# Weighted sums with 128 rows and 32 stationary columns, and another order of the opening, in a gated cross-attention and expert kernel

**Profile.** The page is one execution under the profiler, slowest core; times in us unless marked ns, Lnnn a source line. Parts: engine busy times, 40 slices in busy tenths (PEclk is TensorE's granted clock), DMA queues, the critical chain, the costliest instruction groups (busy, mean ns, idle before and its releaser), DMA issues.

```text
span 101.7 us, 2804 instructions; the slowest of 8 cores (99.6 to 101.7 us)
## 1 busy us (share of the span) xinstructions
PE 91.8 (90%) x1145; PEld 82.7 (81%) x1145; DVE 59.1 (58%) x136; ACT 52.2 (51%) x95; POOL 47.4 (47%) x70
## 2 busy tenths in 40 slices
PE   6666899899979999999999999999995999999970
PEld 3254699588969999999999989989894789999860
DVE  3014690974798592785654753014635499785991
ACT  1331556798285676585566634965000562575610
POOL 5025935214046520599996009974932000266840
PEclk9995555999999999999999999999999999999999
DMA  0779968697400000000000000000000000000002
GB/s 2 149 138 380 380 181 185 201 228 191 134 0 6 0 3 6 0 3 6 3 0 0 6 0 0 6 0 0 0 0 0 6 0 0 0 0 6 0 0 103
DMA packets 2892, 5.92 MB, mean 58 GB/s; under 512 B 320, under 2 KB 1216, under 8 KB 2880
## 3 DMA queue, kind: packets, MB, share of 16 engines
q1 hardware_dynamic: 2448, 5.38, 18.0%
q10 hardware_dynamic: 432, 0.37, 2.1%
HBM read 5.48 MB, written 0.26 MB: 56 GB/s over the span
## 4 chain that ended last, share of the span: by engine, by line
PE 71%; DVE 10%; DMA 7%; ACT 3%; issue 3%; POOL 1%; DVEq 1%; ACTq 0%
PE ring_banks L516 28%; PE ring_banks L495 13%; DMA xc_s<-in_xc 7%; PE ring_banks L503 4%; PE ring_banks L431 3%; DVE nmax L937 2%; PE ring_banks L469 2%; PE ring_banks L447 2%; PE ring_banks L617 2%; PE ring_banks L481 2%; PE ring_banks L620 2%; PE ring_banks L465 2%; PE ring_banks L618 2%; DVE g L1078 1%; DVE hs L1068 1%
## 5 line engine op out<-in xcount | busy, mean ns | idle before, releaser
L516 PEld LDWEIGHTS ring_banks<-u,ex 64*128 64x128 f32 x512 | 30.3, 188 | 1.7 <-PE ring_banks L516 0.4
L516 PE MATMUL ring_banks<-u,ex 64*128 64x65 f32 x512 | 30.9, 271 | 0.1
L937 DVE TENSOR_REDUCE nmax<-ring_banks 128x4 fp32r<-128x1024 f32 x16 | 19.4, 1223 | 12.2 <-PE ring_banks L469 9.3
L760 ACT ACTIVATE ex<-ring_banks 128x1024 f32<-128x1024 f32 x16 | 16.3, 1023 | 8.3 <-PE ring_banks L503 8.3
L1183 POOL TENSOR_TENSOR w_lo<-w_raw,w_hi 128x768 fp32r<-128x768 f32 x9 | 16.4, 1831 | 6.3 <-ACT w_hi L772 6.2
L1262 POOL TENSOR_TENSOR x<-x,ys 128x256 f32<-128x256 f32 x7 | 5.1, 735 | 9.7 <-ACT ys L868 9.4
L1173 POOL TENSOR_TENSOR cl<-xc_s,ch 128x256 fp32r<-128x256 f32 x4 | 3.0, 738 | 12.8 <-ACT ch L716 12.8
L495 PE MATMUL ring_banks<-xh,kh 64*128 64x256 f32 x64 | 8.3, 336 | 0.0
L751 ACT ACTIVATE mx<-ring_banks 97x256 fp32r<-97x256 f32 x10 | 3.8, 384 | 7.3 <-PE ring_banks L481 7.3
L772 ACT ACTIVATE w_hi<-w_raw 128x768 fp32r<-128x768 f32 x9 | 7.4, 838 | 0.0
L495 PE MATMUL ring_banks<-xh,kl 64*128 64x256 f32 x64 | 6.9, 295 | 0.0
(11 more groups left out here) (130 smaller groups left out, 203.8 us busy)
## 6 DMA issues: line engine op xcount, KB each, us to landing
w_raw<-in_w_all SPq DMA_DIRECT2D x9, 384.0 KB, 4.1
xc_s<-in_xc SPq DMA_DIRECT2D x1, 512.0 KB, 8.9
xc_s<-in_xc ACTq DMA_DIRECT2D x2, 128.0 KB, 6.0
wqk_s<-in_wqk SPq DMA_DIRECT2D x2, 128.0 KB, 5.3
wvo_s<-in_wvo SPq DMA_DIRECT2D x1, 256.0 KB, 7.7
xc_s<-in_xc SPq DMA_DIRECT2D x1, 256.0 KB, 8.1
xr<-in_xres SPq DMA_DIRECT2D x1, 256.0 KB, 9.2
out<-x SPq DMA_DIRECT2D x2, 128.0 KB, 1.9
```

Source lines behind the costliest of these rows:

```text
L516: mm = pe.matmul(sum_units(d)[:, g, JB * (k % 2) + ib, :], ex[d % 4][rows, g, jb, P * ib:P * ib + P], u[b % 2][rows, jb, 2 * k + g, :], st ...
L760: act.activation(ex[d % 4][:, :, :, :].rearrange("j g b i -> j g (b i)"), ring_of("P", d), ACT.Exp).then_inc(exp_done, 1)
L937: dve.tensor_reduce(columns, ring_of("S", s).rearrange("i g (p j) -> i g p j", j=N), AX.X, ALU.max, negate=True).then_inc(max_done, 1)
```

**Timings so far.**

| | before |
|---|---|
| time, median of 3 runs (lowest, highest) | 103.01 us (102.92, 103.53) |
| profiled execution: its own time | 103.54 us |
| profiled execution: span of the slowest core | 101.7 us (the eight cores: 99.6 to 101.7) |
| TensorE matmul busy | 91.8 us, 90% |
| TensorE weight load busy | 82.7 us, 81% |
| VectorE, ScalarE, GpSimd busy | 59.1, 52.2, 47.4 us |
| share of the chain that ended last | TensorE 71%, VectorE 10%, DMA 7% |
| L516 (weighted sums) as matmul | 64x128 weights, 64x65 moving, f32, 512 instructions, 30.9 us busy |

**Task.**

```python
# x, ctx: (32, 64, 256); 8 heads of 64; i and j run over 256 positions
q = einsum('oc,bcn->bon', Wq, layernorm(x)); k, v = split(einsum('oc,bcm->bom', Wkv, ctx))
attn = softmax(einsum('bhdi,bhdj->bhij', q, k), axis=-1)
out = einsum('bhij,bhdj->bhid', attn, v)
x = x + tanh(g_xattn) * (Wout @ out + bout)
t = layernorm(x)                                  # 2048 tokens of 256
y = sum of the two best of 8 experts, weighted    # silu(t w1) * (t w3) @ w2
z = shared expert of the same form
x = x + tanh(g_ffn) * (y + z)
```

**Change tried.** The weighted sums take both halves of the keys' rows in one matmul of 128 rows, and split the 128 outputs into four groups of 32 stationary columns. Each duo has one bank, filled and divided by itself, so the separate wait between own and crossed halves is gone. The last two duos are added into the pair's accumulator on VectorE instead of into a tile of their own. In the opening, the load of the value weights is issued after the first x has landed, and that of the last two sequences after the value weights; the first keys and scores stand ahead of the second key weights and of the value projections in the orders of the engines. Some idle-time matmuls on zeros (`keep_busy`) are moved. GpSimd's weight splits and head additions change places.

```diff
-BUSY = {"start": 15, "products": 4, "keys": 3, "scores": 4, "maxima": 4, "last": 8}
+BUSY = {"start": 15, "products": 3, "keys": 2, "scores": 2, "values": 1, "maxima": 4}
...
-        o = [sb(f"o{q}", [P, NG, 2, 2 * JB, C]) for q in range(2)]
+        o = [sb(f"o{q}", [P, 4, 2 * JB, C]) for q in range(2)]
...
-            banks = ring_of("P", d) if d == DUOS - 2 else pa_banks
-            return banks[:, :, 0:2 * JB * UC].rearrange("p g (k c) -> p g k c", c=UC)
+            return (ring_of("P", DUOS - 2)[:, 0, :] if d == DUOS - 1 else pa[d % 2])[:, 0:2 * JB * UC].rearrange("p (k c) -> p k c", c=UC)
...
+            sp.wait_ge(x0_in, 16)
             sp.dma_start(wvo_s[:, :, :], wvo).then_inc(wvo_in, 16)
             sp.dma_start(xc_s[:, 1, :, :], xc[:, 1, :, :]).then_inc(xc1_in, 16)
+            sp.wait_ge(wvo_in, 16)
             sp.dma_start(xc_s[:, 2:B, :, :], xc[:, 2:B, :, :]).then_inc(xc_in, 16)
...
-            def half_sums(d, last):
+            def weighted(d):
...
-                for ib in range(JB):
-                    for jb in range(JB):
-                        for g in range(2):
-                            rows = rows_of(g ^ crossed)
-                            mm = pe.matmul(sum_units(d)[:, g, JB * (k % 2) + ib, :], ex[d % 4][rows, g, jb, P * ib:P * ib + P], u[b % 2][rows, jb, 2 * k + g, :],
-                                           start=(not last and ib + jb == 0 and (alone or k % 2 == 0)), stop=(last and ib + jb == 2 and (alone or k % 2 == 1)))
...
+                for g in range(2):
+                    for ib in range(JB):
+                        for jb in range(JB):
+                            for q in range(0, P, STEP):
+
+                                mm = pe.matmul(sum_units(d)[q:q + STEP, JB * g + ib, :], ex[d % 4][:, g, jb, P * ib + q:P * ib + q + STEP], u[b % 2][:, jb, 2 * k + g, :],
+                                               start=(jb == 0), stop=(jb == JB - 1))
+                mm.then_inc(av_filled, 1)
...
             keep_busy(BUSY["products"], ring_of("G", 0))
+            ring("G", 0)
             key_projections(1)
-            ring("G", 0)
+            keep_busy(BUSY["scores"], ring_of("M", 0))
+            ring("S", 0)
+            keep_busy(BUSY["values"], ring_of("M", 0))
             value_projections()
-            ring("S", 0)
-            ring("S", 1)
             ring("G", 1)
             ring("M", 0)
+            ring("S", 1)
             ring("P", 0)
+            keep_busy(BUSY["maxima"], ring_of("M", 1))
...
+                if n == 2:
+                    weighted(2)
+                weighted(2 * n - 1)
                 if n == HALVES:
-                    last_sums()
                     break
-                own_halves(n - 1)
...
                 ring("S", 2 * n + 4)
-                other_halves(n - 1)
+                weighted(2 * n)
                 ring("M", n + 3)
...
+            def divided(d):
...
+                dve.reciprocal(rz[:, b, k, :], sum_units(d)[:, :, C]).then_inc(rz_done, 1)
...
+                dve.tensor_tensor(o[b % 2][:, k, :, :], sum_units(d)[:, :, 0:C],
+                                  rz[:, b, k, :].unsqueeze(2).broadcast_to([P, 2 * JB, C]), ALU.mult).then_inc(norm_done, 1)
...
+            for e in range(HALVES - 2, EXPERTS):
+                weights_low(e)
             token_rstd(PAIRS - 1)
```

**Predicted.** The prediction took TensorE to bound the kernel between 23 and 73 us. Its terms: 103.0 - 13.9 (sums) + 3.5 (VectorE, ScalarE) + 0.5 (tail) - 1 (opening) = 92.1, taken as 92.5 us, range 88.5 to 99.5.

**After the run.** Run time went down by 7.4%.

| | before | after |
|---|---|---|
| time, median of 4 runs (lowest, highest) | 102.97 us (102.62, 103.53) | 97.54 us (95.24, 99.73) |
| ratio after to before | | 0.9257, 95% interval 0.9183 to 0.9331 |
| profiled execution: its own time, span of the slowest core | 103.54, 101.7 us | 99.73, 97.6 us |
| spans of the eight cores | 99.6 to 101.7 us | 89.2 to 97.6 us |

Two of the four runs after (99.60 and 99.73 us) were slow ones, which the ratio leaves out; it puts the kernel at 95.3 us, while the profile is of the one of 99.73 us.

The account below looks back on a forecast made before the run.

Parts of the forecast that it names:

- Main cause of the gain: Weighted sums, largest item on TensorE's chain: four 32-column tiles stand side by side, a duo taking 0.87 us instead of 1.73.
- The size of that gain: Weighted sums on TensorE: 13.5 ns an instruction at full clock with 65 columns, 13.9 us off TensorE.
- Where the gain goes: Turns of two duos: VectorE and ScalarE, busy 85 to 92%, make TensorE wait some 0.4 us each, losing 3.5 us.
- The opening: x ahead of value weights, first scores ahead of value projections, where TensorE ran at half clock: 1 us gained.
- The tail: Last duos keep four additions; GpSimd has three 1.8 us weight splits ahead of the last tokens' inverse deviation: 0.5 us lost.
- The other side: Narrow tiles have a fixed time of about 35 ns: duo 2.24 us, kernel near 110 us; slower by over 1%: 0.09.

**Why the prediction was right, and which of its terms were not.**

The forecast was 92.5 us with a range of 88.5 to 99.5; the kernel came to 95.3 us (ratio 0.9257 of 102.97 us). The main cause was foreseen. That the number came within 3 us is in part luck: the forecast took 2.9 us too much off for the sums, and the 3.5 us that it gave back for VectorE and ScalarE stood in for pauses of TensorE that it did not know.

**Main cause of the gain: right.** The forecast said that four tiles of 32 columns stand side by side, so that the weighted sums, the largest item on TensorE's chain, get cheap. Measured: a duo of sums takes 1.04 us where it took 1.73, 11.0 us less over 16 duos. With the tile widened to all 128 columns, and nothing else changed, a duo took 1.93 us and the kernel 104.4 us; so the tile's width is the cause, not the 128 rows, the one bank a duo or the opening. The Trainium skill, "TensorE: Matmul & The Clock Gate", section "Measured speedup vs the span model", gives a measured speedup of 2.38 for three column tiles of 32 with 512 moving columns. That column tiles overlap agrees with the trace: matmuls with a mean of 227 ns each start 16.3 ns apart. The ratio measured here is another one, with 65 moving columns: four tiles of 32 take 65 ns where one of 128 columns takes 121, a factor of 1.86.

**The size of that gain: too large.** The forecast took 13.5 ns an instruction (0.87 us a duo, 13.9 us in all) by scaling the value projections of the kernel before from half to full clock; there, at half clock, 32 loads in 0.95 us had cost some 24 ns apiece. Measured for the sums were 16.3 ns, so 2.9 us less gain. The changed kernel runs the same value projections at full clock, and they show that the scaling was at fault:

```profile
8.93 0.59 PEld L402 LDWEIGHTS ring_banks<-wvo_s 64*64 64x64 f32 x32 [0.47 <-issue]
```

That is some 15 ns apiece, counted in the same way, and not half of 24: twice the clock made these instructions only 1.6 times as fast.

**Where the gain goes: the step that failed.** The forecast let 3.5 us be lost to VectorE and ScalarE, which would be busy for 85 to 92% of a turn of two duos. That such a share makes TensorE wait was wrong: with 64-column tiles VectorE was busy for 7.5 and 9.2 us in two windows of 10 us, TensorE for 10.0 and 9.8 us in the same, and the stretch from the first to the last sum took 39.0 us, against 49.3 before: the cheaper duos, 16 x (1.73 - 1.08) = 10.4 us, explain all of that. In the changed kernel TensorE waited 0.8 us for VectorE during the sums on core 0, and not at all on the three cores whose pauses stayed short. What cost the time instead was not in the forecast: the changed kernel needs 13 blocks of program of 16 KB instead of 9, and TensorE comes to the end of a block before the next is there. Every pause lies at a border of 256 instructions and ends 1.1 to 1.6 us after the end of a code transfer. On core 0 TensorE stood still for 0.89 and 2.45 us under the weight loads; behind the longer pause the clock was granted at 0.5, the lower level, and 64 instructions took 1.89 us instead of 1.04. So the stretch of the sums took 46.9 us there and 42.1 us on a core with short pauses, where 49.3 - 11.0 = 38.3 us were to be had. With half as many instructions (64-column tiles, 1.08 us a duo) the pauses were gone and the kernel took 92.3 us, ratio 0.8987; with 32-column tiles over half of the keys, again half as many instructions, seven of eight cores had none above 0.2 us. With eight of the nine expert weight loads left out, the ratio was 0.9082: the loads lengthen the pauses, about 1.9% of the time, by delaying the start of a code transfer, and some of the pauses stay without them.

The Trainium skill, "Runtime: NRT & Kernel Launch", section "Instruction fetch mechanics", says that code comes in 16 KiB blocks of 256 instructions and that crossing a block is mostly hidden. The block agrees: pauses lie 256 instructions apart, and the longer program has 257 matmuls and loads more for each transfer more. Hidden it was not, with a block of 126 matmuls and their loads used up in 3.4 us.

**The opening: forecast 1 us, measured 1.1 us, though the trace seems to show 4.** The first sum starts 3.9 us earlier on core 0, but only some 2 us earlier at the median of the cores. With the old opening put back alone, the kernel took 95.9 us (ratio 0.936), 1.1 us more, which its interval does not set apart from nothing. Its sums, which started later, met shorter pauses: 42.0 us from first to last on core 0 instead of 46.9.

**The tail: forecast 0.5 us worse, measured 0.8 us better.** From the start of the last sum to the end it was 29.0 us and is 28.2. The suspected wait for GpSimd's three weight splits did not show; the likely reason is that the pauses made the sums end late enough. The mechanism was sound: with 64-column tiles, where the sums end earlier, those splits stood on the chain with 5.38 us, and the tail took 29.5 us on a core whose last sum started at 58.0.

**The other side.** A fixed cost of 35 ns an instruction would have made the kernel slower. The array took 16.3 ns, so no such floor exists down to there.

On core 0 the parts add up: 3.9 us from the opening, 2.5 from the stretch of the sums and 0.8 from the tail make the 7.2 us between spans of 101.7 and 94.5 us. These are two single executions, though, and that of the changed kernel took 99.7 us, not 95.3. The kernel with the old opening was profiled at 95.7 us, and its cores paused for 2.3 to 3.4 us, against 2.6 to 5.0: the pauses belong to an execution of 95.7 us too, but how long they are in the changed kernel at 95.3 us no trace shows.

That the code was late is shown by the times of the transfers, by the pauses one block apart and by three runs that had fewer instructions or loads. No run delayed or advanced a code transfer by itself: padding the 64-column kernel with waits was to lengthen the program alone, and failed, as the waits cost too much time of their own. What starts a code transfer stays open. The traces only bound it: from the first sum on, none in the changed kernel began before TensorE had entered the block ahead of the one that it brought.

**What to carry to other kernels.**

Split the stationary side of a matmul with few moving columns into column tiles, but no narrower than it takes: two tiles of 64 columns cost 1.08 us a duo, four of 32 cost 1.04, and the second form needs twice the instructions for the sums. When a rewrite doubles the instructions of an engine that is the bottleneck, count its code transfers and look for idle time without a releaser, above all while large loads run. A stage that starts earlier is worth only what is still there at the end: put the part back alone before crediting it.

**What the runs showed of the hardware that was not expected.**

- The cost of an f32 matmul with 65 moving columns on 128 rows was 121, 34 and 16.3 ns an instruction for 128, 64 and 32 stationary columns. From 128 to 64 columns it fell by a factor of 3.6, from 64 to 32 by 2.1, so two tiles of 64 already take all of the gain but 0.04 us a duo.
- A 16 KB code transfer holds about 256 instructions, and TensorE can use them up faster than they come: pauses of up to 3.4 us, all whole multiples of 256 instructions apart. A transfer took 0.9 us or more, and TensorE entered no block sooner than 1.1 us after the block's transfer had ended.
- Behind a pause of 2.45 us the granted clock stood at 0.5 from 30.8 to 34.2 us on core 0. It fell to 0.5 in the same way on the four other cores with a pause of 2.0 to 3.4 us in the sums, and on none of the three whose longest was 1.1 to 1.6 us. With the old opening it also fell behind one of 1.5 us, on one core of eight.
- Twice the clock was not half the time for small tiles: 32 weight loads with 64x64 tiles took 0.95 us at half clock and 0.59 us at full clock.
- Waits on a semaphore that has long been reached are not free in TensorE's stream: 32 more instructions of that kind lengthened a duo from 1.08 to between 2.39 and 3.40 us, some 40 to 70 ns each.
